# Cross-attention and a mixture of experts on one core: a tile's maxima one pipeline step sooner

### What does this kernel compute?

```python
def xattn(x, context, mask, Wq, Wk, Wv, Wo):
    q, k, v = x @ Wq, context @ Wk, context @ Wv      # split into 16 heads of 16
    scores = einsum("bhid,bhjd->bhij", q, k) * 16 ** -0.5
    scores = where(mask, scores, -max)
    out = einsum("bhij,bhjd->bhid", softmax(scores), v)
    return out @ Wo
x = x + xattn(layernorm(x), ctx, mask, Wq, Wk, Wv, Wo)
x = x + ffn(layernorm(x))     # ffn: shared SwiGLU + the two best of 7 routed SwiGLUs, by a router
```

### What does the change do?

`score`, the maxima, `top`, the query and the first layer norm move one step ahead: in step t they now treat tile t+1 (the query tile t+2, the statistics tile t+3). `score_T` and the subtraction of tile t stand together. The query's result `qT` and the probabilities `probT` get a second buffer. On TensorE the router's matmul comes ahead of the query. On ScalarE two of the four exps come ahead of the copy of `o_s`, the other two at the step's end, and `top_T` comes behind `both_T`. Each engine has one step more at the front. (The loads of x and GpSimd's part are shifted by one tile in the same way.)

```diff
-            qT = sb("qT", [P, KT * P])
+            qT = sb("qT", [P, 2, KT * P])
+        probT = (probT_0, sb("probT_1", [P, RG, 4 * P]))
```

TensorE:

```diff
             def step(s, has, tile, batch):
-                if has(0):
-                    pe.wait_ge(dv_qt, tile(0) + 1)
...
-                    score(batch(0))
+                if has(1):
+                    pe.wait_ge(dv_qt, tile(1) + 1)
...
+                    score(batch(1), (s + 1) % 2)
+                if has(0):
...
-                    score_T(batch(0))
+                    score_T(batch(0), s % 2)
+                    pe.wait_ge(ac_top, tile(0) + 1)
+                    subtract_top()
                 if has(-1):
...
-                if has(0):
-                    pe.wait_ge(ac_top, tile(0) + 1)
...
-                    subtract_top()
-                if has(1):
-                    pe.wait_ge(ac_rows, tile(1) + 1)
-                    query()
                 if has(-LX):
...
                     last.then_inc(pe_r, 1)
+                if has(2):
+                    pe.wait_ge(ac_rows, tile(2) + 1)
+                    if has(1):
+                        pe.wait_ge(ac_top, tile(1) + 1)
+                    query()
```

ScalarE:

```diff
             def step(s, has, tile):
...
+                if has(0):
+                    ac.wait_ge(pe_st, tile(0) + 1)
+                    soften(0, s % 2)
+                    soften(1, s % 2)
                 if has(-1):
                     ac.wait_ge(pe_o, tile(-1) + 1)
                     copy(o_s[:].rearrange("p n t -> p (n t)"), ps[:, G0, :]).then_inc(ac_o, 1)
+                if has(2) or has(-LX):
...
+                if has(1):
+                    ac.wait_ge(pe_top, tile(1) + 1)
+                    copy(top_T[:], ps[:, G0 + 3, 0:P]).then_inc(ac_top, 1)
                 if has(0):
-                    ac.wait_ge(pe_top, tile(0) + 1)
-                    copy(top_T[:], ps[:, G0 + 3, 0:P]).then_inc(ac_top, 1)
...
-                    for j in range(RG):
-                        nc.scalar.activation(probT[0:M, j, :], ps[0:M, S0 + j, :], ACT.Exp, scale=HD ** -0.5).then_inc(ac_exp, 1)
+                    soften(2, s % 2)
+                    soften(3, s % 2)
```

VectorE:

```diff
             def step(s, has, tile):
-                if has(0):
-                    maximum(tile(0) + 1)
+                if has(1):
+                    maximum(tile(1) + 1)
```

More of the change, by code:

```diff
@@ L121, in program @@
         xnT, xn2T = both_T[:, cut(0, KT), :], both_T[:, cut(KT, KT), :]
-        probT = part("A", RG, 4 * P)
         o_s = part("A", 4, P)
+        probT_0 = part("A", RG, 4 * P)
         xin = part("B", 2, D)
@@ L307, in step @@
                     sp.dma_start(x1_d[cut(tile(-3) * P, P), :], x1[:, (s + 1) % 2, :]).then_inc(st_x1[(s + 1) % 2], 16)
-                if has(1) and has(1 + UNROLL):
-                    sp.wait_ge(ac_xn, tile(1) + 1)
-                    sp.dma_start(xa[:, (s + 1) % UNROLL, :], x[cut(tile(1 + UNROLL) * P, P), :]).then_inc(ld_xa[(s + 1) % UNROLL], 16)
+                if has(2) and has(2 + UNROLL):
+                    sp.wait_ge(ac_xn, tile(2) + 1)
+                    sp.dma_start(xa[:, (s + 2) % UNROLL, :], x[cut(tile(2 + UNROLL) * P, P), :]).then_inc(ld_xa[(s + 2) % UNROLL], 16)
                 if has(-LX):
@@ L313, in step @@
                     sp.dma_start(xn2_d[cut(tile(-LX) * P, P), :], xn2[:, s % 2, :]).then_inc(st_xn2[s % 2], 16)
-            phase_a(sp, step, -1, TILES + LX - 2)
+            phase_a(sp, step, -2, TILES + LX - 2)
             sp.wait_ge(ac_xn, TILES)
@@ L386, in step @@
                     deviation(mv2[:, (s + 1) % 2, :], po_eps2, po_pow2, po_dev2, tile(-3) + 1)
-                if has(2):
-                    po.wait_ge(dv_ag1, tile(2) + 1)
+                if has(3):
+                    po.wait_ge(dv_ag1, tile(3) + 1)
                     apart(po)
-                    deviation(mv1[:, s % 2, :], po_eps1, po_pow1, po_dev1, tile(2) + 1)
+                    deviation(mv1[:, (s + 1) % 2, :], po_eps1, po_pow1, po_dev1, tile(3) + 1)
                 if has(-1):
@@ L398, in step @@
                                      w_hi[0][:, cut(o, PIECE)].bitcast(F32), ALU.subtract).then_inc(po_wlo, 1)
-            phase_a(po, step, -2, TILES + 2)
+            phase_a(po, step, -3, TILES + 2)
             po.wait_ge(dv_pos, 1)
@@ L467, in row_group, with score, score_T @@
                 return cut(j * RGP, RGP)
-            def score(batch):
+            def score(batch, slot):
                 for half in range(KT):
                     for j in range(RG):
-                        i = mm(ps[:, G0 + j, cut(half * 2 * M, 2 * M)], qT[row_group(j), cut(half * P, P)],
+                        i = mm(ps[:, G0 + j, cut(half * 2 * M, 2 * M)], qT[row_group(j), slot, cut(half * P, P)],
                                keys[row_group(j), batch, half, :], start=True, stop=True)
                 i.then_inc(pe_s, 1)
-            def score_T(batch):
+            def score_T(batch, slot):
                 for q in range(4):
@@ L481, in score_T @@
                         mm(ps[0:M, S0 + j, cut(q * P, P)], keys[row_group(j), batch, q // 2, cut(q % 2 * M, M)],
-                           qT[row_group(j), cut(q // 2 * P, P)], start=q == 0, stop=False, skip_group_check=True)
+                           qT[row_group(j), slot, cut(q // 2 * P, P)], start=q == 0, stop=False, skip_group_check=True)
             def subtract_top():
@@ L490, in subtract_top, with attend @@
                 i.then_inc(pe_st, 1)
-            def attend(batch):
+            def attend(batch, slot):
                 for n in range(4):
@@ L497, in attend @@
                         i = mm(ps[row_group(c), G0, cut(n * P, P)], vals[0:M, batch, 4 * n + c, :],
-                               probT[0:M, j, cut((2 * half + e) * P, P)], start=True, stop=True)
+                               probT[slot][0:M, j, cut((2 * half + e) * P, P)], start=True, stop=True)
                 i.then_inc(pe_o, 1)
@@ L513, in step @@
             def step(s, has, tile, batch):
-                if has(0):
-                    pe.wait_ge(dv_qt, tile(0) + 1)
-                    if tile(0) == 0:
+                if has(1):
+                    pe.wait_ge(dv_qt, tile(1) + 1)
+                    if tile(1) == 0:
                         pe.wait_ge(dv_keys, 1)
@@ L521, in step @@
                         pe.wait_ge(dv_ont, tile(-3) + 1)
-                    score(batch(0))
+                    score(batch(1), (s + 1) % 2)
+                if has(0):
                     if tile(0) == 0:
                         pe.wait_ge(dv_vals, 1)
+                        pe.wait_ge(dv_minus, 1)
                     if has(-1):
@@ L530, in step @@
                         pe.wait_ge(dv_l, tile(-LX - 1) + 1)
-                    score_T(batch(0))
+                    score_T(batch(0), s % 2)
+                    pe.wait_ge(ac_top, tile(0) + 1)
+                    subtract_top()
                 if has(-1):
-                    if has(0):
-                        pe.wait_ge(dv_max, 4 * tile(0) + 1)
-                    else:
+                    if has(1):
+                        pe.wait_ge(dv_max, 4 * tile(1) + 1)
+                    elif has(-2):
+                        pe.wait_ge(dv_norm, tile(-2) + 1)
+                    if not has(0):
                         pe.wait_ge(ac_exp, 4 * tile(-1) + 4)
-                        pe.wait_ge(dv_norm, tile(-2) + 1)
-                    attend(batch(-1))
+                    attend(batch(-1), (s + 1) % 2)
                 if has(-2):
                     pe.wait_ge(dv_norm, tile(-2) + 1)
-                    if has(0):
-                        pe.wait_ge(dv_max, 4 * tile(0) + 2)
+                    if has(1):
+                        pe.wait_ge(dv_max, 4 * tile(1) + 2)
                     elif has(-3):
@@ L545, in step @@
                     transpose_rows(ps[:, G0 + 1, 0:D], att[:]).then_inc(pe_ot, 1)
-                if has(1) or has(-LX):
-                    if has(0):
-                        pe.wait_ge(dv_max, 4 * tile(0) + 3)
+                if has(2) or has(-LX):
                     if has(1):
-                        pe.wait_ge(ac_xn, tile(1) + 1)
-                        i = transpose_rows(ps[:, G0 + 2, 0:D], xn[:, (s + 1) % 2, :])
+                        pe.wait_ge(dv_max, 4 * tile(1) + 3)
+                    if has(2):
+                        pe.wait_ge(ac_xn, tile(2) + 1)
+                        i = transpose_rows(ps[:, G0 + 2, 0:D], xn[:, s % 2, :])
                     if has(-LX):
@@ L555, in step @@
                     i.then_inc(pe_rows, 1)
-                if has(0):
-                    pe.wait_ge(dv_top, tile(0) + 1)
+                if has(1):
+                    pe.wait_ge(dv_top, tile(1) + 1)
                     nc.tensor.transpose(ps[:, G0 + 3, 0:P], top[:].rearrange("p j n -> p (j n)").bitcast(F32), ident_s).then_inc(pe_top, 1)
@@ L563, in step @@
                     i.then_inc(pe_back, 1)
-                if has(0):
```

(66 more changed lines are left out.)

### What did one profiled run look like?

One profiled execution on the slowest core, in us unless ns is written; L12 is line 12 of the kernel. 1 busy time (PEld: TensorE's weight loads), 2 busy tenths in 40 slices (PEclk: granted clock), 3 DMA queues, 4 the chain that ended last, 5 costly groups with the idle time before them and its releaser, 6 DMA issues.

```text
span 1235.3 us, 29998 instructions
## 1 busy us (share of the span) xinstructions
PE 1182.6 (96%) x11659; PEld 1124.0 (91%) x11660; DVE 590.5 (48%) x1297; ACT 454.7 (37%) x809; POOL 358.4 (29%) x473
## 2 busy tenths in 40 slices
PE   6999999979999999999999999999999999999995
PEld 3788777759999999999999999999999999999995
DVE  4666666645733333336344544544435435443432
ACT  0566666534432223224224333422324324332231
POOL 1343334420177400002322323322332332333222
PEclk9999999978999999999999999999999999999998
DMA  4222222123332201112311414141213221121121
GB/s 160 83 76 77 76 70 70 58 74 141 129 53 52 51 26 51 51 43 81 87 23 33 137 18 136 30 126 32 34 30 110 47 34 18 33 34 30 21 34 18
DMA packets 59641, 76.80 MB, mean 62 GB/s; under 512 B 17576, under 2 KB 55976, under 8 KB 58536
## 3 DMA queue, kind: packets, MB, share of 16 engines
q1 hardware_dynamic: 42176, 36.93, 10.2%
q0 software_dynamic: 16160, 19.22, 9.4%
q10 hardware_dynamic: 1240, 19.75, 4.1%
HBM read 53.26 MB, written 22.84 MB: 62 GB/s over the span
## 4 chain that ended last, share of the span: by engine, by line
PE 88%; DMA 4%; issue 3%; ACT 2%; DVE 1%; POOL 0%; POOLq 0%; SPq 0%; ACTq 0%; DVEq 0%
PE ps L628 45%; PE ps L614 23%; PE ps L481 3%; PE ps L497 3%; PE ps L588 3%; PE ps L510 2%; PE ps L473 2%; PE ps L600 2%; DMA out_rows<-arena,rows_s 2%; PE ps L579 1%; ACT arena L701 1%; PE ps L562 1%; PE ps L488 1%; DMA arena<-xn_d 1%; PE ps L461 1%
## 5 line engine op out<-in xcount | busy, mean ns | idle before, releaser
L628 PE MATMUL ps<-xT_hi,w_hi 128*128 128x256 f32 x1664 | 471.8, 284 | 0.8 <-DVE arena L940 0.8
L628 PE MATMUL ps<-xT_lo,w_hi 128*128 128x256 f32 x1664 | 471.6, 283 | 0.0
L628 PE MATMUL ps<-xT_hi,w_lo 128*128 128x256 f32 x1664 | 471.4, 283 | 0.0
L725 ACT ACTIVATE arena<-ps 128x512 f32<-128x512 f32 x208 | 124.2, 597 | 547.1 <-PE ps L628 545.3
L628 PEld LDWEIGHTS ps<-xT_hi,w_hi 128*128 128x128 f32 x1664 | 320.2, 192 | 1.0 <-DVE arena L940 1.0
L628 PEld LDWEIGHTS ps<-xT_lo,w_hi 128*128 128x128 f32 x1664 | 320.2, 192 | 0.0
L628 PEld LDWEIGHTS ps<-xT_hi,w_lo 128*128 128x128 f32 x1664 | 320.1, 192 | 0.0
L940 DVE TENSOR_TENSOR arena<-arena,ps 128x512 f32<-128x512 f32 x208 | 142.9, 687 | 334.5 <-PE ps L628 332.0
L419 POOL DMA_INDIRECT out_rows<-arena,rows_s x74 | 120.8, 1633 | 431.4 <-DVE rows_s L963 387.6
L614 PE MATMUL ps<-w_hi,hid_hi 128*128 128x256 f32 x832 | 240.3, 289 | 0.2 <-issue 0.2
L614 PE MATMUL ps<-w_lo,hid_hi 128*128 128x256 f32 x832 | 236.1, 284 | 0.0
(11 more groups left out here) (131 smaller groups left out, 1109.9 us busy)
## 6 DMA issues: line engine op xcount, KB each, us to landing
raw<-in_experts ACTq DMA_DIRECT2D x6, 3072.0 KB, 10.4
arena<-in_x SPq DMA_DIRECT2D x64, 128.0 KB, 2.8
raw<-in_experts SPq DMA_DIRECT2D x2, 3072.0 KB, 10.0
x_d<-x SPq DMA_DIRECT2D x32, 128.0 KB, 3.5
xn_d<-xn SPq DMA_DIRECT2D x32, 128.0 KB, 2.7
arena<-xn_d SPq DMA_DIRECT2D x16, 256.0 KB
arena<-x_d SPq DMA_DIRECT2D x16, 256.0 KB
out_rows<-arena SPq DMA_DIRECT2D x16, 256.0 KB
```

The costliest lines, as they stand in the source:

```text
L628: i = mm(ps[:, bank, cut(f * BLK, BLK)], w[par][:, cut(o, P)], a[:, k, :], start=k == 0 and n == 0, stop=k == KT - 1 and n == 2)
L725: nc.scalar.activation(gate[:, p % 2, :], ps[:, GATE + p % 2, :], ACT.Silu).then_inc(b_silu[p], 1)
```

### What were the times without the change?

| | before |
|---|---|
| time, median of 3 (range) | 1243.28 us (1241.16 to 1245.13) |
| profiled execution: time, span | 1237.09 us, 1235.3 us |
| busy in the span: PE, DVE, ACT, POOL | 1182.6, 590.5, 454.7, 358.4 us |
| busy in 178 to 210 us: PE, DVE, ACT, POOL | 31.42, 21.13, 18.60, 13.73 us |
| `score` begins in two neighbouring steps | 186.66 and 194.07 us: a step of 7.41 us |

### What did the forecast say?

A loop through four engines' queues, about 7.8 us a step, was to set the pace, above TensorE's 7.1. Plus 10 (steady steps), plus 5 (extra front step), minus 2 to 3 (end), about plus 12: 1255 us, between 1245 and 1264.

### What happened to the run time?

Slower: a run takes 0.87% more time than it did.

The kernel after takes 1255.09 us (median; 1252.24 to 1257.61), the kernel before 1242.22 us (1240.52 to 1245.13). The ratio is 1.0087, 95% interval 1.0052 to 1.0123: slower by 12.9 us, under 1%. The profiled executions stand further apart, 1237.09 and 1256.38 us (spans 1235.3 and 1254.5 us): that of the kernel before is the fastest of all its executions on record, whose others took 1237.66 to 1249.51 us.

The account below looks back on a forecast made before the run.

Parts of the forecast that it names:

- The loop: ScalarE's copy of o_s through TensorE, VectorE, GpSimd, normalisations and two exps to the next copy: 0.4 us above today's step.
- the fill: Pipeline's front: one step more, put at 5 us from the first step's 6.5 us without transposed scores, subtraction and exps.
- The loop's length: One turn from copy of o_s to the next: 5.74 + 1.1 (normalisations) + 1.02 (two exps) = 7.86, say 7.8 us.
- The path up to the first normalisation: From o_s's copy through transposes back, division, statistics and GpSimd to ScalarE's next first normalisation: 5.74 us.
- The steady part: The about 26 steps in which all parts take part, each 0.4 us longer: plus 10 us.
- The end: The last steps of the pipeline, which lack the scores and the maxima: minus 2 to 3 us.
- The other side: GpSimd's statistics run early enough, no loop closes, step 7.1 us, 9 us back against 3 for filling: 1237 us; faster 0.11.

### Why was the prediction right?

The forecast was 1255 us against 1255.09 measured, by a loop that the new order closes. The loop is what happened, but that the two numbers meet within 0.1 us is luck: two terms of the sum were off in opposite directions and cancelled in part, and the fill differs by 3 us between two profiles with the old order on TensorE.

**Main cause: a loop through the queues of four engines, closed by two exps.** On ScalarE the change puts two of a tile's four exps between the normalisations and the copy of `o_s`, attend's result. The copy lets TensorE transpose back; VectorE then divides and takes the second layer norm's statistics; GpSimd's norm chain of these stands ahead of the other layer norm's chain, whose result ScalarE's first normalisation of the next step needs; behind the normalisations stand the exps, and behind these the copy. After the change one turn takes 7.67 us without slack, and the step is 7.67. Swapping GpSimd's two chains, which takes a chain and a normalisation out of the loop, brought the step to 7.02 us and the kernel to 1235.61 us; the same swap without the change left 1240.13 against 1240.17 us; with the exps back at the end of the step, the router's matmul behind the query again and the rest of the change kept, the step was 7.31 and the time 1244.99 us. So the longer step comes from the order on ScalarE in front of GpSimd's order, not from the lead or the second buffers. Without the loop the 25 steps between the starts of steps 5 and 30 took 175.4 us, with it 192.5 us: it costs 17 us, nearly all that lies between a gain of 4.6 us and a loss of 12.9. The lead does cost the longer fill, which is there in either case.

**The loop's length** was forecast at 7.8 us; it measured 7.67. The path up to the first normalisation was right (5.74 forecast, 5.72 measured); normalisations and exps are a little shorter than assumed (1.00 and 0.95 us from start to start, where 1.1 and 1.02 were counted).

**The steady part** was to cost 10 us. Between the starts of steps 5 and 30 (step t attends tile t-1 in both kernels) lay 185.2 us before, from 60.74 to 245.91, and 192.5 us after, from 71.01 to 263.55: 7.41 and 7.70 us a step (a few steps take 8.0), 7.4 us in all. This is the loop's price against the step before, 7.41, and not against the 7.02 that TensorE could do.

**The fill is the mis-sized term.** One step more at the front was put at 5 us; by step 5 the kernel after is 10.3 us behind (71.01 against 60.74). The added step alone takes 7.1 us, since its maxima, transposes and query follow one another with pauses on TensorE, and the two steps behind it are longer as well, 7.9 and 7.7 in place of 6.5 and 6.1. The forecast took the first step's length before and subtracted; it didn't see that from the first scores on TensorE's matmuls run slow, for another 4 to 5 us before and 19 us after: the same scores took 1.41 us, later 0.81. In one run ten idle transposes in the added step's pauses ended the slow stretch at about 36 in place of 47 us and brought the scores of tile 4 forward by 3.8 us. The 10.3 us belong to this pair of profiles: when the kernel before was profiled with GpSimd's chains swapped, and so with the same order on TensorE, the slow stretch lasted until about 39 us and step 5 began at 63.82, 3.1 us later. Against that run the fill costs 7.2 us.

**The end** gave back 2.3 us (from step 30's start to the experts 35.4 us before, 33.1 after), as forecast (2 to 3). Sum in the profiled pair: 10.3 + 7.4 - 2.3, 15.3 us before rounding, where 12 were forecast. A further 1.3 us is the experts' first block on a slower TensorE (granted clock 0.50 from 295 to 300 and 0.73 from 300 to 305 us after, 0.56 from 280 to 285 and 1.00 from 285 to 290 us before), and 2.6 us of the profiled pair's difference lie in the rest of the experts, where the change does nothing. From their first matmul to the end of the span the experts took 954.0 and 953.8 us in the two profiles with the order before, and 957.9 to 960.7 us in the four with the new order; no run tells why, nor how the medians' 12.9 us divide.

**The other side.** The forecast priced the case without the loop at 1237 us with a step of 7.1; with the loop opened the kernel took 1235.61 us with 7.02. The gain that the change had in store on TensorE is real, and a wait elsewhere hid it.

### What carries over to other kernels?

When stages of several tiles stand in fixed queues, moving an operation in one queue can close a loop through the others: follow each operation to itself in the next step, add the starts, and compare with the step. Before giving up such a change look for the cheapest order inside the loop that can be turned round; here the order of two independent chains on GpSimd was worth 1.4% of the time (a ratio to the kernel before of 0.9946 in place of 1.0087). A step more at the front of a pipeline is priced by its chain of dependences, at the rate that TensorE has at that moment.

### What did the hardware show that was not expected?

From 28 to 48 us the profile grants TensorE its full clock (1.00, the 2.4 GHz level) in both kernels (us, then busy time and count of PE, PEld, DVE, ACT, POOL, clock, DMA; the kernel before first):

```profile
28.00:48.00 20.00, 18.48 (x343) 14.88 (x343) 11.43 (x35) 10.43 (x23) 4.91 (x13) 1.00 0.36 142
...
28.00:48.00 20.00, 16.12 (x201) 13.42 (x198) 8.36 (x26) 5.73 (x13) 2.90 (x8) 1.00 0.37 143
```

And yet the same 16 score matmuls take 1.41 us at 27.60 before, and at 27.70, 34.79 and 42.66 after, and 0.81 later. Before the change the rate rose at about 32 us, after TensorE had worked since 27.60 with one pause of 0.37 us; after it at about 47 us, behind a stretch that began at 42.66. Work without a pause did not always raise it: the stretch from 34.79 to 39.2 after the change did not, nor did the first matmuls of the kernel, which in the timeline before follow one another from 10.05 to 24.5 us and are slow too:

```profile
15.34 8.58 PE L461 MATMUL ps<-raw 128*77 128x256 f32 x16
...
193.03 1.11 PE L588 MATMUL ps<-consts_s,attT 128*128 128x256 f32 x4
```

(0.54 us for each matmul over 256 columns there, 0.28 later.) In the run of the kernel before with GpSimd's chains swapped the second tile's scores were slow as well (1.41 at 35.39), so the order of the work alone doesn't fix the moment. The Trainium skill, "TensorE: Matmul & The Clock Gate", Part 1, says of the recorded events of the clock gate: "Don't fully trust per-event HAM data". The granted 1.00 beside 1.41 us agrees.

Busy matmuls did not tell how full TensorE was. From 178 to 210 us (the same columns) the matmuls are busy for 31.42 of 32 us before, with a step of 7.41:

```profile
178.00:210.00 32.00, 31.42 (x529) 25.51 (x532) 21.13 (x68) 18.60 (x38) 13.73 (x37) 1.00 0.22 68
```

After, with 7.67:

```profile
178.00:210.00 32.00, 29.01 (x509) 24.29 (x511) 22.75 (x68) 16.58 (x36) 12.73 (x34) 1.00 0.22 68
```

With GpSimd's chains swapped, 31.42 again, and a step of 7.02:

```profile
178.00:210.00 32.00, 31.42 (x548) 26.71 (x541) 22.48 (x74) 21.49 (x43) 13.00 (x35) 1.00 0.26 80
```

The weight loads' time (PEld) does follow the step: 24.29, 25.51, 26.71 us for 7.67, 7.41, 7.02, or 5.8 to 5.9 us of loads in every step. The Trainium skill, "Perfetto Trace Analysis", section "Identifying the Most-Contended Engine", says that matmul busy time is a poor measure of how close a kernel is to its bound and that weight-load busy time is a better one; these three rows agree.
